# Buffer counts of a fused Mamba-style block: three weight buffers, 20 exponentials ahead, five input tiles

## The diff under test

Five sizes change. The first stage has five `xt` buffers and loads a tile one step earlier. `wch` goes from two buffers to three, `dAb` from 26 to 20, and `ypb` from four to two.

```diff
-    xt = [salloc(p0, "xt%d" % i, [128, DM], F32) for i in range(4)]
+    xt = [salloc(p0, "xt%d" % i, [128, DM], F32) for i in range(5)]
...
-            bx = i % 4
+            bx = i % 5
...
         cuts = (0, 1, 3, 10, 20, None)
-        for j in range(NT + 4):
+        offs = (0, 2, 3, 4, 5)
+        for j in range(NT + 5):
             for st in range(5):
-                i = j - st
+                i = j - offs[st]
                 if 0 <= i < NT:
                     a, b = cuts[st], cuts[st + 1]
                     for fn in tiles[i][a:b]:
...
-    wch = [salloc(mstk, "wch%d" % i, [128, 2048], BF16) for i in range(2)]
+    wch = [salloc(mstk, "wch%d" % i, [128, 2048], BF16) for i in range(3)]
...
-    NDA = 26
+    NDA = 20
     dAb = [salloc(mstk, "dAb%d" % i, [128, CH], BF16) for i in range(NDA)]
...
-    ypb = [salloc(mstk, "ypb%d" % i, [128, CH], BF16) for i in range(4)]
+    ypb = [salloc(mstk, "ypb%d" % i, [128, CH], BF16) for i in range(2)]
...
         for mg in range(16):
-            wb = mg % 2
+            wb = mg % 3
...
         def emit_yc(i):
             n, q = bodies[i]
-            b = i % 4
+            b = i % 2
```

## What the kernel has to compute

```python
xn = _layernorm(x)
x = x + _L0_attn_ref(xn, ...) + _L0_ffn_ref(xn, ...)

# _L0_attn_ref (d_inner 2048, n_state 16, dt_rank 64, chunks of 256 tokens)
xr = x @ W_in.T + b_in
xc, res = jnp.split(xr, 2, axis=-1)
u = silu(causal depthwise conv of width 3 of xc, + conv_b)
dlt, Bm, Cm = jnp.split(u @ W_x.T, [dt_rank, dt_rank + n_state], axis=-1)
delta = softplus(dlt @ W_dt.T + b_dt)
A = -jnp.exp(A_log)
dA = exp(delta * A);  dBu = delta * Bm * u
# within each chunk, from a zero state:
carry = a * carry + bu
y = sum over n_state of carry * c
y = y * silu(res)
return y @ W_out.T + b_out

# _L0_ffn_ref: xq quantised to 8 bits per token, weights ternary
gate = silu(xq @ wq_gate.T); up = xq @ wq_up.T
return act_quant(gate * up) @ wq_down.T
```

## The kernel as it stood

| | |
|---|---|
| time, median of 2 runs | 5233.82 us (5233.4 to 5234.24) |
| profiled execution, its own time | 5227.33 us |
| its span, slowest core (core 1) | 5225.6 us |
| spans of the 8 cores | 5173.2 to 5225.6 us |
| VectorE (DVE) busy | 3804.9 us, 73% |
| ScalarE (ACT) busy | 1864.9 us, 36% |
| TensorE (PE) busy | 1653.6 us, 32% |
| chain that ended last | DVE 36%, issue 18%, DMA 18%, PE 16%, ACT 11% |
| of it, DMA wch<-s_winT | 4% |
| input projection of chunk 0 | from 310 us, no scan beside it |
| input projections of chunks 1 to 7 | 74.2 to 83.4 us of loads each where traced whole, beside scans |

### Profiler output for the unedited kernel

The page is one execution under the profiler, slowest core; times in us unless marked ns, Lnnn a source line. Parts: engine busy times, 40 slices in busy tenths (PEclk is TensorE's granted clock), DMA queues, the critical chain, the costliest instruction groups (busy, mean ns, idle before and its releaser), DMA issues.

```text
span 5225.6 us, 46594 instructions; the slowest of 8 cores (5173.2 to 5225.6 us)
## 1 busy us (share of the span) xinstructions
PE 1653.6 (32%) x7308; PEld 829.4 (16%) x7308; DVE 3804.9 (73%) x10735; ACT 1864.9 (36%) x4106; POOL 151.4 (3%) x252
## 2 busy tenths in 40 slices
PE   0134101410320051023105102310200388876776
PEld 0122000200110030012002001200000133333332
DVE  3436888888888888888888888888888565653232
ACT  1335443434443534344333432433223022223342
POOL 0100000000000000000000000000000000000000
PEclk9996555755655565565557555655555688898998
DMA  7432002301410240032003001200100332330666
GB/s 261 151 107 73 0 29 71 115 0 48 121 45 0 89 125 0 20 122 64 0 0 117 1 0 53 65 0 0 49 0 0 110 118 93 104 92 29 207 214 199
DMA packets 311052, 378.37 MB, mean 72 GB/s; under 512 B 15522, under 2 KB 253218, under 8 KB 308644
## 3 DMA queue, kind: packets, MB, share of 16 engines
q1 hardware_dynamic: 282532, 266.34, 16.9%
q0 software_dynamic: 26496, 96.48, 5.5%
q10 hardware_dynamic: 1728, 12.58, 0.7%
HBM read 329.22 MB, written 46.14 MB: 72 GB/s over the span
## 4 chain that ended last, share of the span: by engine, by line
DVE 36%; issue 18%; DMA 18%; PE 16%; ACT 11%; DVEq 1%; SPq 0%; ACTq 0%; POOL 0%; POOLq 0%
DVE hbuf L676 11%; DVE dbub L669 6%; ACT dAb L660 4%; DMA wch<-s_winT 4%; DVE ypb L698 4%; DMA wdqt<-s_wdq 3%; DVE ypb L694 3%; PE psI L509 2%; PE psBC L639 2%; PE psP L1118 2%; DVE yA L701 2%; PE psBC L646 2%; DMA s_wdq<-wdstg 2%; DMA wqf<-wuT 2%; DMA wo_buf<-s_woutT 1%
## 5 line engine op out<-in xcount | busy, mean ns | idle before, releaser
L676 DVE TENSOR_TENSOR_SCAN hbuf<-dAb,dbub 128x256 bf16<-128x256 bf16 x2048 | 1407.0, 687 | 212.3 <-ACT dAb L660 211.1
L660 ACT ACTIVATE dAb<-delta_t,alneg 128x256 bf16<-128x256 bf16 x2048 | 904.8, 499 | 24.4 <-DVE hbuf L676 24.2
L639 PE MATMUL psBC<-shstB,ones 1*128 1x256 f32 x256 | 143.4, 659 | 1955.5 <-DVE shstB L636 1955.5
L650 ACT ACTIVATE Bsb<-psBC 128x256 bf16<-128x256 f32 x128 | 49.3, 385 | 1867.8 <-PE psBC L646 1808.7
L669 DVE TENSOR_TENSOR dbub<-du_t,Bsb 128x256 bf16<-128x256 bf16 x2048 | 587.9, 287 | 5.9 <-ACT Bsb L650 2.4
L701 DVE TENSOR_TENSOR yA<-yA,ypb 128x256 f32<-128x256 f32 x1024 | 435.3, 425 | 109.5 <-DVE ypb L698 4.5
L639 PEld LDWEIGHTS psBC<-shstB,ones 1*128 1x128 f32 x256 | 60.0, 289 | 2010.5 <-issue 2010.5
L509 PE MATMUL psI<-xnsc,wch 128*128 128x256 bf16 x2048 | 325.1, 327 | 155.1 <-DMA wch<-s_winT 135.4
L698 DVE TENSOR_TENSOR ypb<-ypb,pa 128x256 bf16<-128x256 bf16 x896 | 261.8, 292 | 95.6 <-DVE ypb L694 3.2
L694 DVE TENSOR_TENSOR ypb<-hbuf,Csb 128x256 bf16<-128x256 bf16 x1024 | 275.5, 269 | 0.0
L751 PE MATMUL psOut<-wo_buf,gated 128*128 128x512 bf16 x256 | 114.6, 448 | 493.2 <-DVE gated L723 432.6
(11 more groups left out here) (156 smaller groups left out, 3337.6 us busy)
## 6 DMA issues: line engine op xcount, KB each, us to landing
wch<-s_winT SPq DMA_DIRECT2D x128, 512.0 KB, 4.2
wdqt<-s_wdq SPq DMA_DIRECT2D x64, 1024.0 KB, 6.6
wo_buf<-s_woutT SPq DMA_DIRECT2D x64, 512.0 KB, 4.5
wab<-wgT POOLq DMA_DIRECT2D x32, 512.0 KB, 3.9
wab<-wuT POOLq DMA_DIRECT2D x32, 512.0 KB, 3.8
wab<-wdT POOLq DMA_DIRECT2D x32, 512.0 KB, 3.6
wqf<-wgT SPq DMA_DIRECT2D x64, 256.0 KB, 3.4
wqf<-wuT SPq DMA_DIRECT2D x64, 256.0 KB, 3.3
```

What stands on the lines that cost most here:

```text
L639: P.op("tensor", lambda t, bk=bk: t.matmul(psBC[bk][:, 0:CH], ones2[64:65, 0:128], shstB[64:65, :], start=True, stop=True), reads=["shB", ...
L660: P.op("scalar", lambda s, q=q, n=n, b=b: s.activation(dAb[b][:], delta_t[p][:, q * CH:(q + 1) * CH], AF.Exp, bias=0.0, scale=alneg[:, q * ...
L676: P.op("vector", lambda v, b=b, b3=b3: v.tensor_tensor_scan(hbuf[b3][:], dAb[b][:], dbub[b3][:], 0.0, ALU.mult, ALU.add), reads=["dA:%d" % ...
```

## Expected

VectorE, busy 73% of the span, was taken to set the time, above all by 2,048 scans behind ScalarE's exponentials. 5233.8 - 42 - 12 + 8 = 5188 us, stated as 5192, 8 times in 10 between 5155 and 5235.

## Measured

The kernel needs nearly the same time, 0.28% less.

| | before | after |
|---|---|---|
| median, us | 5222.94 (42 runs, 5210.72 to 5244.3) | 5208.31 (43 runs, 5199.32 to 5230.38) |
| ratio of the two | | 0.9972, 95% interval 0.9965 to 0.998 |
| profiled execution, us | 5227.33 | 5206.22 |
| spans of the 8 cores, us | 5173.2 to 5225.6, mean 5202.2 | 5175.0 to 5204.6, mean 5188.0 |

The kernel became faster by 14.6 us, 0.28%. The median of before is now 5222.94 us, over more runs than the two that gave 5233.82 us. Against it, the sum of the prediction (-42, -12 and +8 us) foretold a gain three times as large.

The account below looks back on a forecast made before the run.

Parts of the forecast that it names:

- the sum of the prediction: Whole kernel: 5233.8 - 42 (overlapped rounds) - 12 (round 0) + 8 (shorter ring) = 5188 us, stated as 5192.
- six microseconds in each overlapped round: Input projections beside scans: third wch buffer removes three quarters of VectorE's 8.2 us wait, some 6 us in seven rounds, 42 us.
- The projection of the first chunk: Round 0, before any scan: about half of its 25.1 us of bare waits for loads should go, 12 us.
- The shorter ring and the two `ypb` buffers: Scans: broadcast holds ScalarE some 16 bodies ahead; 8 us allowed on VectorE for chunk ends; two ypb buffers cost nothing.
- The strongest way to slower: Chunk ends: six fewer exponentials ahead lose six bodies in each of eight chunks, 91 us; 5325 us if third buffer gives nothing.
- The fifth input tile: First stage: the fifth xt buffer brings nothing, as x is waited for once, 11.3 us at the very start.
- The likeliest time, 5192 us: Whole kernel: predicted time 5192 us, 8 times in 10 between 5155 and 5235.
- within 2%: Whole kernel: chance 0.94 of staying within 2%, against 0.04 faster and 0.02 slower by over 2%.
- The last 4 us of the forecast: Whole kernel: the sum of 5188 us was stated as 5192, since part of the stalls moves on to the broadcast.

## Review

### Why the prediction was right or wrong

**The main cause.** The gain of 14.6 us is the third weight buffer, worth 23.5 us by itself (the kernel before with that buffer alone ran at 0.9955 of its time), less some 4 to 7 us that the fifth input tile and its earlier load cost in the first stage (that stage's change alone: ratio 1.0013). The third buffer earns 12.2 us in the projection of the first chunk, where nothing runs beside it (55.4 to 43.2 us), and only some 10 us in the whole stretch of the seven later projections and the scans beside them (3740.9 to 3730.7 us, on the mean of the cores). There VectorE sets the pace, and its waits were hardly for the loads: it waits 205.3 us for exponentials before the change, 192.6 us after, and 191.6 us in a kernel that leaves out all of those loads.

**The step that failed: six microseconds in each overlapped round.** The prediction took one input projection, at 923 us on core 1, where TensorE waits 15.9 us for weight loads and VectorE 8.2 us for exponentials. It put all of the 8.2 us down to the loads, took three quarters away, some 6 us, and multiplied by seven: 42 us. The term measured 10.2 us, or 7.8 us against the mean of five profiles with two buffers. The mechanism was right. The longest of VectorE's waits in that stretch starts with a load:

```profile
942.91 5.85 PE L509 MATMUL psI<-xnsc,wch 128*128 128x256 bf16 x32 [4.35 <-DMA wch<-s_winT]
...
944.88 0.48 ACT L539 ACTIVATE xc_t<-psI,bint 128x256 f32<-128x256 f32 x1 [4.95 <-PE psI L509]
...
945.92 0.69 DVE L676 TENSOR_TENSOR_SCAN hbuf<-dAb,dbub 128x256 bf16<-128x256 bf16 x1 [3.12 <-ACT dAb L660]
```

TensorE waits 4.35 us for the load, ScalarE stands in its program order at the copy of the product, and the exponential behind that copy comes 3.12 us late for VectorE. The size was wrong, in two factors. The price of the round: with all these loads left out, 3.2 of the 8.2 us stay in the same stretch on the same core, and with the change 4.0 us stay, so the round gave 4.2 us and not 6; and 8.2 us was itself the highest of five profiles with two buffers (the others had 4.5 to 7.7 us there). The factor of seven: on the mean of the cores, VectorE's waits beside the seven projections were 4.9, 8.7, 9.4, 6.9, 4.7, 4.8 and 4.6 us, and without the loads 5.4 us in the first and some 4.1 us in each other. The loads cost 4.6, 5.3 and 2.8 us in three rounds and under 1 us in each of the other four, 14.0 us in all; the prediction had priced a dear round and counted it seven times. Leaving the loads out took 13.7 us off these waits in the whole stage, and 18.8 us off the kernel; 42 us was never there.

What no buffer removes is above all the restart after each broadcast of B and C: ScalarE stands at its copy of the broadcast until VectorE has shuffled the row out, and in the case shown the next exponential ends 3.8 us after the shuffle begins, with a stall of 1.91 us on VectorE. In the kernel without the loads, 139 of 191.3 us of these waits on core 5 end within 8 us behind a shuffle.

**The projection of the first chunk: right.** Its 25.1 us of bare waits were expected to halve, 12 us. It fell by 12.2 us with the whole change, and by 11.8 us with the buffer alone, from an average of 55.7 us in five other profiles with two buffers to 43.9 us.

**The shorter ring and the two `ypb` buffers: the reasoning right, the price too high.** The prediction said that the broadcast holds ScalarE some 16 bodies ahead, within a ring of 20, and still allowed 8 us for the chunk ends. With the ring of 20 and the two `ypb` buffers alone the ratio is 0.9999 (0.9988 to 1.001). ScalarE's wait for buffers rose from 24.2 to 65.0 us and VectorE's wait stayed, 205.3 against 204.6 us. The strongest way to slower, 91 us lost at the chunk ends, did not occur: here the producer that waited for buffers was ahead, and its further 41 us of waiting cost nothing that the ratio shows.

**The fifth input tile: wrong.** It was said to bring nothing, since x is waited for only once, for 11.3 us. It does bring nothing there, but the first stage loses some 4 to 7 us elsewhere. It ends at 309.4 us on the average of four kernels with the old stage, at 313.0 us with the whole change, at 315.9 us with the new stage alone and at 314.2 us with the fifth buffer alone. With four buffers the fifth x load had waited 18.4 us for one to come free, and SyncE's queue with it; that had kept its next 2 MB weight load 5.9 us behind ScalarE's. Released, both go out within 0.4 us. The one that the next cast needs lands after some 19 us (issued at 29.92, cast at 48.87 us) instead of 9.7 (28.72, 38.41). The Trainium skill, "DMA: Bandwidth & Descriptors", section "Issuing engines are not separate DMA queues", states that transfers started by different engines run on the same 16 DMA engines and interleave; by that the two loads would slow each other, and this trace agrees, 19 us for one of two against 9.7 us for one mostly alone. That this delay is what lengthens the stage is argued from the traces; no kernel kept five buffers and held the second load back. The prediction looked at who waited for x, and not at what the queue did next once it no longer waited.

**The outcome.** The likeliest time, 5192 us, was put 42 us under the 5233.8 us that the sum started from; the kernel gained 14.6. That it would stay within 2% was right, and so was the direction. The time itself missed by only 16 us, and part of that is luck: 5233.8 us came from two runs, and over 42 runs the kernel before takes 5222.9 us. Replace 42 by 10, 8 by 0, and take off 6 for the first stage: 10 + 12 - 6 = 16 us, against 14.6. The last 4 us of the forecast, for stalls that move on to the broadcast, can't be told apart in these profiles, though ScalarE's wait for the broadcast did grow, from 1808.7 to 1843.2 us on the slowest cores.

### What to carry to other kernels

A wait in one engine is not the price of the wait behind it: before a stall of the pacing engine is put down to a load, see how long that engine still stalls in rounds where the load came in time, since what repeats there is the floor. Before the price of one round is multiplied, read all of them: here three of seven held nearly all of it (12.7 of 14.0 us). A producer waiting for a free buffer in a ring is ahead, and as here the ring can shrink as long as its consumer does not begin to wait. A buffer that lets an in-order queue run on also moves all that stands behind it in that queue; look at what it will then transfer, and beside what.

### What the runs showed of the hardware that was not expected

With three loads of 512 KB in flight instead of two, one load takes longer to land: median 5.2 us instead of 4.2. They also follow each other faster: in the projection that begins at 1838 us on core 5 (1840 us before) the sixteen loads go out within 66.8 us instead of 76.9, and the same 77 us, which after the change take in some loads of the next step too, carried 177 GB/s instead of 144. The windows view (length, then busy time and instructions of PE, PEld, DVE, ACT and POOL, granted clock, DMA share, GB/s), before and after:

```profile
1838.00:1915.00 77.00, 43.89 (x244) 28.53 (x242) 65.99 (x197) 31.30 (x77) 2.14 (x4) 0.76 0.50 144
```

```profile
1838.00:1915.00 77.00, 42.14 (x262) 27.99 (x260) 67.68 (x206) 32.37 (x82) 2.14 (x4) 0.81 0.61 177
```

VectorE's busy time in it rose by only 1.7 us. Two 2 MB loads from two queues, sent out 0.34 us apart, landed after 15.5 and 18.9 us, and the one needed first came last; with the second sent 5.9 us later, as the kernel before did by accident, the first landed after 9.6 us. By the two first stages that head start is worth some 5 us (314.2 against 309.4 us), an estimate that takes the whole difference to come from it.
